# Adjacency blocks loaded two at a time in the first half of a graph-normalised layer

### What is the reference?

```python
N, D = 8192, 128                       # x: (8192, 128), adj: (8192, 8192), all float32
lambda_max = 1.0 + relu(lambda_)
alpha = (2.0 * lambda_max - 2.0) / lambda_max
beta = 2.0 / lambda_max
Ak = alpha * I + beta * adj
d = power(Ak.sum(axis=1), -0.5)        # inf -> 0
A = d[:, None] * Ak * d[None, :]
out = layernorm(x + A @ x, axis=-1)    # eps 1e-5
```

### What does the change do?

Two blocks of one step up to 6, both flat, both summed or both multiplied only, and at most three places apart in the order of loads, are loaded by one DMA of 2 MB into slots 2k and 2k + 1, which lie side by side in SBUF, if both slots came free at least 8 places of the order earlier. The pairs lie in DRAM as [128, 2, 2048], so that each partition's 16 KB are contiguous; single blocks lie in an array of their own. A pair has one semaphore, that of its first block (`lead`). Singles of these steps choose their slot by how it leaves pairs free. Seven constants of the planner's forecast are set lower, and with them `split` chooses other halves.

```diff
+PAIR_US = 4.9
+PAIR_TO = 6
+PAIR_LEAD = 8
-PLAIN_US = 1.73
-SPLIT_US = 1.41
-HI_US = 1.06
-LO_US = 1.2
-GATHER_US = 0.65
+PLAIN_US = 1.71
+SPLIT_US = 1.395
+HI_US = 1.05
+LO_US = 1.14
+GATHER_US = 0.62
-SUM_US = 2.4
-MARGIN_US = 0.3
+SUM_US = 2.35
+MARGIN_US = .1
...
         def land(b):
             nonlocal dma
-            dma = max(dma, ended.get(b.prev, 0.0) + 0.3) + LOAD_US
-            landed[b] = dma + 1.0
+            if b in landed:
+                return
+            both = [b, b.mate] if b.mate else [b]
+            for v in both:
+                dma = max(dma, ended.get(v.prev, 0.0) + 0.3)
+            dma += PAIR_US if b.mate else LOAD_US
+            for v in both:
+                landed[v] = dma + 1.0
...
-            s = min(free, key=freed)
...
+            if b.lead:
+                continue
+            at = self.at[b]
+            mate = next((v for v in self.loads[i + 1:i + 4] if not v.lead and step_of[v] == step_of[b] <= PAIR_TO
+                         and (v.flat, v.sum_no is None) == (b.flat, b.sum_no is None)), None)
+            twos = [s for s in free if s % 2 == 0 and s + 1 in free
+                    and max(freed(s), freed(s + 1)) + PAIR_LEAD <= at]
+            if mate and twos:
+                s = min(twos, key=lambda v: max(freed(v), freed(v + 1)))
+                b.mate, b.at_dram = mate, len(self.pairs)
+                self.pairs.append((b, mate))
+            else:
+                s = min(free, key=freed)
+                if step_of[b] <= PAIR_TO:
+                    s = max((v for v in free if freed(v) + PAIR_LEAD <= at), default=s,
+                            key=lambda v: (freed(v ^ 1) if v ^ 1 in free else at, -freed(v)))
+                mate, b.at_dram = None, len(self.singles)
+                self.singles.append(b)
...
             def load(b):
...
-                sp.dma_start(slots[b.slot][:, :], adj_block(b)).then_inc(slot_loaded[b.slot], 16)
+                if b.lead is not b:
+                    return
+                for v in (b, b.mate):
+                    if v and v.prev:
+                        slot_free(sp, v.prev)
+                if b.mate:
+                    sp.dma_start(twos[b.slot // 2][:, :, :], pairs[b.at_dram]).then_inc(slot_loaded[b.slot], 16)
+                else:
+                    sp.dma_start(slots[b.slot], singles[b.at_dram]).then_inc(slot_loaded[b.slot], 16)
```

More of the change, by code:

```diff
@@ L72, in __init__ @@
         self.halves = []
-        self.slot = self.round = None
-        self.after_sum = self.after_flat = self.after_product = None
+        self.slot = self.prev = self.lead = self.mate = self.at_dram = None
+        self.turn = 0
 class Item:
@@ L383, in place @@
         last = [None] * SLOTS
-        rounds = [0] * SLOTS
+        turns = [0] * SLOTS
+        self.pairs, self.singles = [], []
+        step_of = {}
+        for st in self.steps:
+            for kind, e in st.order:
+                for b in [e] if kind == "sum" else e.blocks if kind == "mul" else []:
+                    step_of.setdefault(b, st.t)
         free = set(range(SLOTS))
@@ L393, in freed @@
             return self.release[last[s]] if last[s] else 0
-        for b in self.loads:
+        for i, b in enumerate(self.loads):
             if b in opening:
@@ L408, in place @@
                 free -= {self.y_late}
-            s = min(free, key=freed)
[L410 to L421, removed]
+            if b.lead:
[16 more added lines that the diff above has]
+                self.singles.append(b)
+            turns[s] += 1
+            for v, to in ((b, s), (mate, s + 1)):
+                if v:
+                    assert freed(to) < at
+                    v.slot, v.prev, v.lead, v.turn = to, last[to], b, turns[s]
+                    last[to] = v
 def flat_parts(j, n):
@@ L433, in flat_parts, with gnn_resnorm @@
     return parts
-def gnn_resnorm(nc, x, adj, flat, lam, out):
+def gnn_resnorm(nc, x, pairs, singles, lam, out):
     N = x.shape[0]
@@ L450, in gnn_resnorm @@
     first_resident = NP - RESIDENT
-    adj_rows = adj.rearrange("c r p f -> (c r p) f")
     x_rows = x.rearrange("(r p k) d -> (r p) (k d)", p=P, k=K)
@@ L494, in gnn_resnorm @@
         with ExitStack() as early:
-            slots = [early.enter_context(nc.sbuf_tensor(f"slot{s}", [P, K * W], F32)) for s in range(SLOTS)]
-        slots_r = [sb(f"slot_r{s}", [P, K * W], F32R) for s in range(SLOTS)]
+            twos = [early.enter_context(nc.sbuf_tensor(f"slot{s}", [P, min(2, SLOTS - s), K * W], F32))
+                    for s in range(0, SLOTS, 2)]
+        twos_r = [sb(f"slot_r{s}", [P, min(2, SLOTS - s), K * W], F32R) for s in range(0, SLOTS, 2)]
+        slots = [twos[s // 2][:, s % 2, :] for s in range(SLOTS)]
+        slots_r = [twos_r[s // 2][:, s % 2, :] for s in range(SLOTS)]
         prod = ps("prod", [P, BANKS * 512])
@@ L533, in gnn_resnorm @@
         stored = sem("stored")
[L535 to L538, removed]
         def row_bank(r):
@@ L572, in wait_load @@
         def wait_load(eng, b):
-            eng.wait_ge(slot_loaded[b.slot], 16 * b.round)
+            eng.wait_ge(slot_loaded[b.lead.slot], 16 * b.turn)
         def slot_free(eng, b):
@@ L1032, with laid @@
     NP = x.shape[0] // W
-    blocks = adj.reshape(NP, W, NP, P, K).transpose(2, 0, 3, 4, 1).reshape(NP, NP, P, K * W)
-    flats = []
-    for st in Plan(NP).steps:
-        if st.flats:
-            rows = adj[(st.t + 1) * W:(st.t + 2) * W].reshape(P, K, NP, W)[:, :, [b.c for b in st.flats], :]
-            flats.append(rows.reshape(P, len(st.flats), K * W).transpose(1, 0, 2))
-    arrays = {"x_dram": np.ascontiguousarray(x), "adj_dram": np.ascontiguousarray(blocks),
-              "flat_dram": np.ascontiguousarray(np.concatenate(flats)),
+    plan = Plan(NP)
+    flat_of = {st.t + 1: [b.c for b in st.flats] for st in plan.steps}
+    def laid(b):
+        if b.flat:
+            row = adj[b.r * W:(b.r + 1) * W].reshape(P, K, NP, W)[:, :, flat_of[b.r], :]
+            return row.reshape(P, -1, K * W)[:, b.piece, :]
+        return adj[b.r * W:(b.r + 1) * W, b.c * W:(b.c + 1) * W].T.reshape(P, K * W)
+    arrays = {"x_dram": np.ascontiguousarray(x),
+              "pair_dram": np.stack([np.stack([laid(a), laid(b)], axis=1) for a, b in plan.pairs]),
+              "single_dram": np.stack([laid(b) for b in plan.singles]),
               "lam_dram": np.ascontiguousarray(lam.reshape(1, 1))}
```

### What does the profiler show before the change?

One profiled execution on the slowest core, in us unless ns is written; L12 is line 12 of the kernel. 1 busy time (PEld: TensorE's weight loads), 2 busy tenths in 40 slices (PEclk: granted clock), 3 DMA queues, 4 the chain that ended last, 5 costly groups with the idle time before them and its releaser, 6 DMA issues.

```text
span 937.3 us, 8694 instructions
## 1 busy us (share of the span) xinstructions
PE 822.1 (88%) x2738; PEld 504.0 (54%) x2738; DVE 630.3 (67%) x939; ACT 487.0 (52%) x591; POOL 99.8 (11%) x119
## 2 busy tenths in 40 slices
PE   0077797798798898999999999999999999999995
PEld 0033242243354464545656657576767777777774
DVE  0421520521644566575969898988889999999996
ACT  6353043032073280626362737368697866689772
POOL 2000000000000000000010000000010111334532
PEclk9999999999999999999999999999999999999998
DMA  8999999999999999999999999999989999998961
GB/s 361 422 422 421 423 419 422 422 420 423 420 419 420 421 421 422 420 422 420 422 420 420 402 423 408 420 362 416 420 330 422 421 418 418 419 417 357 371 240 45
DMA packets 56491, 372.81 MB, mean 398 GB/s; under 512 B 6400, under 2 KB 6400, under 8 KB 12544
## 3 DMA queue, kind: packets, MB, share of 16 engines
q1 hardware_dynamic: 56448, 372.27, 96.6%
HBM read 368.05 MB, written 4.19 MB: 397 GB/s over the span
## 4 chain that ended last, share of the span: by engine, by line
PE 53%; DMA 27%; DVE 15%; issue 2%; SPq 1%; ACT 0%; POOL 0%; POOLq 0%; DVEq 0%; ACTq 0%
DMA slot<-adj_dram 23%; PE prod L653 15%; PE resident L653 10%; DVE slot_r L752 9%; PE prod L666 6%; PE prod L668 6%; PE prod L670 6%; DMA slot<-flat_dram 4%; PE resident L666 3%; PE resident L668 3%; PE resident L670 3%; DVE slot L843 1%; DVE part L849 1%; SPq L609 1%; DVE acc L760 1%
## 5 line engine op out<-in xcount | busy, mean ns | idle before, releaser
L978 ACT ACTIVATE hi<-slot 128x1024 fp32r<-128x1024 f32 x209 | 214.1, 1052 | 197.5 <-DMA slot<-adj_dram 135.4
L752 DVE TENSOR_TENSOR slot_r<-slot,hi 128x1024 fp32r<-128x1024 f32 x209 | 248.4, 1219 | 66.3 <-ACT hi L978 65.8
L653 PE MATMUL prod<-slot,y 128*128 128x512 f32 x588 | 266.8, 599 | 28.6 <-DMA slot<-adj_dram 24.3
L987 ACT ACTIVATE slot<-slot 128x2048 f32<-128x2048 f32 (+3 forms) x122 | 172.3, 1413 | 197.7 <-DMA slot<-flat_dram 197.4
L653 PEld LDWEIGHTS prod<-slot,y 128*128 128x128 f32 x588 | 110.5, 191 | 162.6 <-issue 155.5
L653 PE MATMUL resident<-slot,y 128*128 128x512 f32 x336 | 152.9, 596 | 20.3 <-DMA slot<-adj_dram 20.3
L760 DVE TENSOR_TENSOR acc<-acc,prod 128x512 f32<-128x512 f32 x151 | 101.2, 679 | 97.0 <-PE prod L653 94.9
L668 PE MATMUL prod<-slot_r,y_hi 128*128 128x512 f32 x332 | 131.9, 397 | 0.0
L666 PE MATMUL prod<-hi,y_hi 128*128 128x512 f32 x276 | 121.9, 442 | 1.4 <-DVE acc L760 0.9
L653 PEld LDWEIGHTS resident<-slot,y 128*128 128x128 f32 x336 | 61.8, 190 | 95.6 <-issue 94.0
L670 PE MATMUL prod<-hi,y_lo 128*128 128x512 f32 x276 | 108.2, 392 | 0.0
(11 more groups left out here) (94 smaller groups left out, 738.7 us busy)
## 6 DMA issues: line engine op xcount, KB each, us to landing
slot<-adj_dram SPq DMA_DIRECT2D x256, 1024.0 KB, 15.6
slot<-flat_dram SPq DMA_DIRECT2D x87, 1024.0 KB, 13.7
y<-x_dram SPq DMA_DIRECT2D x16, 256.0 KB, 7.3
slot<-x_dram SPq DMA_DIRECT2D x16, 256.0 KB, 14.8
out_dram<-slot SPq DMA_DIRECT2D x16, 256.0 KB, 9.3
lam_sb<-lam_dram SPq DMA_DIRECT2D x1, 0.5 KB, 3.0
```

The source lines that it names most:

```text
L653: mm = pe.matmul(bank(x), y[:, p, k * D:(k + 1) * D], slots[b.slot][:, k * W:(k + 1) * W], start=(begins and done == 1), stop=(last and do ...
L752: nc.vector.tensor_tensor(slots_r[b.slot][:, cols], slots[b.slot][:, cols], hi_part(n, F32), ALU.subtract).then_inc(lo_ready, 1)
L978: nc.scalar.activation(hi_part(n), slots[b.slot][:, h * HALF:(h + 1) * HALF], ACT.Copy).then_inc(hi_ready, 1)
L987: ins = nc.scalar.activation(part_of, part_of, ACT.Copy, accum_out=flat_sum[:, b.r % 2, k, j:j + 1])
```

### What were the times without the change?

| | before |
|---|---|
| median of 3 runs | 939.08 us (939.03 to 939.82) |
| profiled execution, its own time | 939.42 us |
| its span | 937.3 us |
| PE / DVE / ACT busy | 88% / 67% / 52% |
| DMA, mean over the span | 398 GB/s |
| HBM read | 368.05 MB |
| chain that ended last | PE 53%, DMA 27%, DVE 15% |
| granted clock | 0.995 |

### What was predicted before the run?

Loads were taken to bound the kernel up to about 470 us, then PE to 700 us, and DVE's low halves from 740 us. 939.1 - 6.4 (pairs) + 2 (coarser landings, slot waits) - 1 (constants) = 933.7 us, range 926.5 to 941 us.

### What happened to the run time?

New time over old: 1.0148, so slower.

The changed kernel takes 952.07 us (951.40 to 956.77) against 939.25 us: ratio 1.0148, 95% interval 1.0135 to 1.0161, so 13 us slower.

What follows compares the result with a forecast made beforehand.

Steps and rivals of the forecast that it cites:

- That the loads set the time up to 470 us, and all that is won there is passed on: First half: DMA full at 421 GB/s, 2.49 us per 1 MB block; later compute-bound stages only begin earlier by the gain.
- A pair takes 4.9 us instead of 4.98: Loads up to step 6: a 2 MB transfer assumed at 4.9 us against 2 x 2.49, 0.08 us back per pair.
- 80 pairs, which give back 6.4 us: Steps up to 6: perhaps 160 of some 184 blocks go in pairs, 80 pairs at 0.08 us each, 6.4 us gained.
- Both slots must be free ... most of that is buffered; I take off 2 us: Load queue: coarser landings and waits for both slots, mostly buffered by 15.6 us from issue to landing; 2 us lost.
- The forecast's own case for a slower kernel: 2 MB at the same rate, queue holes of 3 to 4 us, DVE chain 1 us longer: 943 us; slower, chance 0.18.
- The new constants relieve PE behind 470 us and give 1 us: More split halves relieve PE in 470 to 740 us but load a full DVE afterwards; 1 us of gain.

### Why was the prediction wrong?

**The main cause.** The changed kernel took 952.1 us and the kernel before 939.25. The loads of the first half are issued in a fixed order, each when its slot's last user is done, so one whose slot comes late holds up all those behind it. A pair waits for two slots at the place of its first block. So the slack of a load, in places of the order, fell in the steps 2 to 6 from 9.4 to 13.2 on average to 8.9 to 11.3. At the turn of a step PE frees nothing for a while, and what is in flight no longer bridges that: the issue stood still for 13 us at 365 us, and the loads ran at 357 GB/s instead of 421 in 375 to 400 us. The loss has three parts by experiment. With the changed kernel's split halves alone, on the slots of before, the kernel took 941.7 us: 2.7 us. With its slots too, but single 1 MB transfers in the order of use, it took 946.5 us: another 4.7 us. The last 5.6 us come with issuing the second block of a pair ahead of its turn, waiting for both slots, and moving both blocks in one transfer. Raising the required slack from 8 to 12 places turned 952.1 us into 936.4, faster than the 939.1 of the kernel before; that leaves 22 of the 60 pairs and nearly the halves of before (286 instead of 300), so it acts on all three parts together. That it is slack by which the slots cost 4.7 us is read from the plan: block by block their mean slack is almost that of before (9.3 to 13.7 places), and it is the least that fell, to 8 places in each of these steps, where it had been between 9 and 12.

The times at which POOL starts on the scaling of a row panel tell in which step the time goes. The rows are those of panels 1, 2, 4, 7, 11, 12 and 13 before and after, and of 1, 2, 4, 7 and 13 with the required slack at 12:

```profile
120.78 1.02 POOL L947 TENSOR_TENSOR rs<-rs,neg_half 128x4 f32<-128x4 f32 x1 [54.20 <-DVE rs L814]
...
192.22 1.01 POOL L947 TENSOR_TENSOR rs<-rs,neg_half 128x4 f32<-128x4 f32 x1 [51.68 <-DVE rs L814]
...
319.95 1.01 POOL L947 TENSOR_TENSOR rs<-rs,neg_half 128x4 f32<-128x4 f32 x1 [48.80 <-DVE rs L814]
...
475.34 1.01 POOL L947 TENSOR_TENSOR rs<-rs,neg_half 128x4 f32<-128x4 f32 x1 [34.59 <-DVE rs L814]
...
654.53 1.01 POOL L947 TENSOR_TENSOR rs<-rs,neg_half 128x4 f32<-128x4 f32 x1 [16.30 <-DVE rs L814]
...
693.66 1.01 POOL L947 TENSOR_TENSOR rs<-rs,neg_half 128x4 f32<-128x4 f32 x1 [12.01 <-DVE rs L814]
...
711.88 1.01 POOL L947 TENSOR_TENSOR rs<-rs,neg_half 128x4 f32<-128x4 f32 x1 [8.35 <-DVE rs L814]
```

```profile
121.83 1.02 POOL L972 TENSOR_TENSOR rs<-rs,neg_half 128x4 f32<-128x4 f32 x1 [53.42 <-DVE rs L839]
...
192.67 1.01 POOL L972 TENSOR_TENSOR rs<-rs,neg_half 128x4 f32<-128x4 f32 x1 [48.62 <-DVE rs L839]
...
320.81 1.01 POOL L972 TENSOR_TENSOR rs<-rs,neg_half 128x4 f32<-128x4 f32 x1 [49.46 <-DVE rs L839]
...
483.70 1.01 POOL L972 TENSOR_TENSOR rs<-rs,neg_half 128x4 f32<-128x4 f32 x1 [34.27 <-DVE rs L839]
...
664.54 1.01 POOL L972 TENSOR_TENSOR rs<-rs,neg_half 128x4 f32<-128x4 f32 x1 [17.58 <-DVE rs L839]
...
706.22 1.01 POOL L972 TENSOR_TENSOR rs<-rs,neg_half 128x4 f32<-128x4 f32 x1 [15.57 <-DVE rs L839]
...
724.46 1.01 POOL L972 TENSOR_TENSOR rs<-rs,neg_half 128x4 f32<-128x4 f32 x1 [8.38 <-DVE rs L839]
```

```profile
123.03 1.01 POOL L972 TENSOR_TENSOR rs<-rs,neg_half 128x4 f32<-128x4 f32 x1 [54.46 <-DVE rs L839]
...
190.79 1.01 POOL L972 TENSOR_TENSOR rs<-rs,neg_half 128x4 f32<-128x4 f32 x1 [49.13 <-DVE rs L839]
...
318.24 1.01 POOL L972 TENSOR_TENSOR rs<-rs,neg_half 128x4 f32<-128x4 f32 x1 [48.34 <-DVE rs L839]
...
471.07 1.01 POOL L972 TENSOR_TENSOR rs<-rs,neg_half 128x4 f32<-128x4 f32 x1 [31.79 <-DVE rs L839]
...
709.15 1.01 POOL L972 TENSOR_TENSOR rs<-rs,neg_half 128x4 f32<-128x4 f32 x1 [8.36 <-DVE rs L839]
```

How late each kernel is against the one before, in us, from one trace each (minus is early):

| panel | 4 | 5 | 7 | 8 | 11 | 12 | 13 |
|---|---|---|---|---|---|---|---|
| the changed kernel | 0.9 | 5.0 | 8.4 | 10.5 | 10.0 | 12.6 | 12.6 |
| its halves alone | 1.1 | 3.9 | 1.5 | 1.0 | 0.6 | 3.2 | 3.2 |
| its halves and slots, single transfers | 0.9 | 3.3 | 4.5 | 4.1 | 3.7 | 7.8 | 7.8 |
| the new constants alone | -0.2 | -0.2 | -1.0 | 0.1 | -1.0 | 1.2 | 1.2 |
| 22 pairs, 12 places of slack | -1.7 | -1.7 | -4.3 | -1.6 | -2.6 | -2.7 | -2.7 |

So about 10 of the changed kernel's 12.6 us arise up to panel 8, where the holes in the loads are: it is 8.4 us late at panel 7, and another hole, 362 GB/s from 480 to 500 us against 421 before, is followed by 2.1 us more at panel 8. The last 2.5 us are of another kind. They come between the panels 11 and 12, where no load is waited for, and PE waits once, 2.6 us, for a low half on DVE. The same wait stands in the kernel with the halves alone, and neither in the kernel before nor in that with 22 pairs:

```profile
PE resident L691 <- DVE slot_r L777: 2.6, 1, 2.6
```

With 12 places of slack the kernel is 2.3 us late at panel 1, behind a wait of 5.2 us for a pair, and 1.4 us early at panel 2.

**That the loads set the time up to 470 us, and all that is won there is passed on: right in its first half.** The changed kernel's holes in the loads made it 8.4 us late at 475 us, and it stayed late. But what is won or lost there is not passed on one for one: with the halves alone 3.9 us of delay at panel 5 shrank to 0.6 at panel 11, and the kernel with 22 pairs was 4.3 us early at panel 7 and 1.6 at panel 8.

**A pair takes 4.9 us instead of 4.98: right, assumed then and seen now.** Full slices ran at 427 to 429 GB/s with pairs against 420 to 422 without, which is 4.9 us for 2 MB. The Trainium skill ("DMA: Bandwidth & Descriptors", "Where 436 GB/s comes from") puts the ceiling at 435 GB/s; the traces agree: the highest slices of any kernel here show 429 and 430.

**80 pairs, which give back 6.4 us: too many.** The planner found 60, so 4.8 us at that price, and the holes ate it. (The blocks loaded in the steps up to 6 are 187, close to the 184 assumed.) At 12 places of slack the 16 pairs of the steps -1 and 0 should give 1.3 us, and panel 2 was 1.4 us early.

**"Both slots must be free ... most of that is buffered; I take off 2 us": the step that failed.** The 15.6 us from issue to landing were read as a cushion that the kernel has. They are a result of how early the slots come free, and the change itself took that away: in 100 to 470 us a block landed 17.4 or 13.6 us after its issue before (median of its two kinds), and a pair 14.3 us and a single block 10.1 us after the change. The term measured more than 10 us and not 2: against the same halves on the old slots (941.7 us) the change lost 10.3 us, and that with the faster transfers in it. The forecast's own case for a slower kernel named just this mechanism, holes in the full queue while pairs wait for two slots, and gave it 3 to 4 us.

**The new constants relieve PE behind 470 us and give 1 us: wrong in sum.** Alone they changed nothing (939.55 us). The relief was there, 1.0 us by panel 11, and the load on DVE took it back before panel 12, where PE waited 1.8 us for low halves. With pairs the choice of halves went further. It was the landing times forecast for the pairs, with whatever constants, that raised the split halves: 296 with the old constants, 285 with the new ones without pairs, 300 with both. 64 instead of 51 of them fell in the load-bound steps 3 to 6, and 236 instead of 230 behind. They cost 2.7 us, nearly all of it in the one wait of 2.6 us for a low half between the panels 11 and 12. The forecast's case for a slower kernel had 1 us for extra low halves.

**What stays open.** From 946.5 us to 952.1 us lie the second block of a pair issued ahead of its turn (947.0 us with that added), the joint wait for two slots, the joint landing, and the faster transfer that works against them. Two single transfers behind a joint wait took 949.8 us, too scattered (944.7 to 953.8 us) to share the rest out. PE's clock is mixed up in it, and the prediction had no term for it. The mean granted clock fell from 0.995 to 0.979. The longest single wait of PE for a block between 100 and 470 us was 2.0 us before and 6.1 us after, and behind such a wait the granted clock of 360 to 380 us fell to 0.83, so part of it ran at 1.2 GHz and the rest at 2.4; 8 matmuls that took 3.67 us took 5.43. In the kernel with two single transfers behind a joint wait the runs get slower as their clock falls (944.7 us at 0.984, 953.8 us at 0.972).

```profile
360.00:380.00 20.00, 13.90 (x38) 7.07 (x37) 14.21 (x19) 6.15 (x7) 0.00 (x0) 0.83 0.95 388
```

```profile
368.09 3.67 PE resident L653 x8
```

```profile
370.15 5.43 PE resident L678 x8
```

Of the 4.7 us that the slots cost, 1.5 us lie between the panels 11 and 12, where that kernel's clock was 0.91 in 680 to 700 us and that of the kernel with the halves alone 1.00; one trace of each doesn't show that this is always so. No run held the clock up by itself, so how much of the last 5.6 us it makes is not shown. Nor is it shown how much of the gain with 12 places of slack is slack and how much the smaller number of pairs in the load-bound steps. That kernel gains 2.7 us where 22 x 0.08 = 1.8 us were to be had; its trace is 1.5 to 1.7 us early at the panels 3 to 6, as that price says, and the rest comes in the compute-bound steps, where the new constants alone gained 1.0 us too and the wait for a low half at panel 12 is missing.

### What carries over to other kernels?

When a load-bound kernel recycles its buffers in a fixed order, the time from issue to landing is the slack that the order happens to leave, and it is spent by whatever makes a load wait for more than it did. Count that slack in the plan before and after, step by step, the least as well as the mean, and take larger transfers only where it is plentiful: 22 pairs with the slack kept won 2.7 us, 60 pairs with it spent and other halves lost 13. And where a planner picks other work from the new forecast, run its choice by itself: it cost 2.7 us here, though its constants alone were worth nothing. Follow a loss to the end of the run before placing it, too: the halves' delay of 3.9 us at panel 5 had nearly gone by panel 11, and what stayed arose behind it.

### What did the hardware show?

With 16 KB contiguous per partition and 2 MB per transfer the loads ran at 427 to 430 GB/s, with 8 KB and 1 MB at 420 to 422; no run changes the one without the other. PE lost clock in stretches where it waited long for one block: 0.83 in 160 to 180 us behind a wait of 5.2 us, and 0.83 in 360 to 380 us behind one of 6.1 us. In the same stretches the kernel before kept 1.00, with as long a total of waits between 100 and 470 us (38 us in 31 waits, against 39 us in 17), but none over 2.0 us. Waits between these lengths went both ways: behind one of 2.6 us for a low half the clock of 680 to 700 us was 1.00 in the changed kernel and 0.91 in that with its slots and single transfers.
